# A new order of groups and engine steps, and more low halves on GpSimd

### Which function is being tuned?

```python
def xattn(q, kv):                       # 4 heads of 128, 750 context rows of 384
    qh, kh, vh = split_heads(q @ Wq.T), split_heads(kv @ Wk.T), split_heads(kv @ Wv.T)
    attn = softmax(qh @ kh.T * 128 ** -0.5)
    return merge_heads(attn @ vh) @ Wo.T + bo

def act_quant(x):                       # per row
    scale = 127.0 / clip(max(abs(x)), EPS)
    return clip(round(x * scale), -128, 127) / scale

def weight_quant(w):                    # ternary, one scale per matrix
    scale = 1.0 / clip(mean(abs(w)), EPS)
    return clip(round(w * scale), -1, 1) / scale

def ffn(x):                             # 512 -> 2048 -> 512
    g = act_quant(x) @ weight_quant(w_gate).T
    u = act_quant(x) @ weight_quant(w_up).T
    h = square(relu(g)) * u
    return act_quant(h) @ weight_quant(w_down).T

x = x + xattn(layernorm(x), ctx)        # x: 16 x 224 x 512, ctx: 16 x 750 x 384
x = x + ffn(layernorm(x))
```

### What does the change do?

SEQ is reordered in the first two thirds (among others, the third value group of the first entry comes ahead of the query group, and the first key group of the second entry ahead of two transposes), nearly every step of PLAN has a new place, and some go to the other engine. ScalarE rounds three weight pieces in place of six and quantises nine chunks in place of eleven. GPSIMD_STEPS has six steps in place of one: context pieces 0 and 2 of the second entry and the low halves of the four output weight pieces. The work of TensorE is the same.

```diff
--- before.py
+++ after.py
@@ -81,18 +81,19 @@
 
 
 SEQ = [
-    ("K", 0, 0), ("K", 0, 1), ("K", 0, 2), ("K", 0, 3), ("V", 0, 0), ("XT", 0, 0), ("XT", 0, 1), ("V", 0, 1),
-    ("Q", 0, 0), ("V", 0, 2), ("S", 0, 0, 0), ("S", 0, 0, 1), ("S", 0, 1, 0), ("S", 0, 1, 1), ("Q", 0, 1),
-    ("T", 0, 0, 0), ("T", 0, 0, 1), ("S", 0, 2, 0), ("S", 0, 2, 1), ("PV", 0, 0), ("T", 0, 1, 0), ("T", 0, 1, 1),
-    ("K", 1, 0), ("WS", 0), ("K", 1, 1), ("PV", 0, 1), ("XT", 1, 0), ("XT", 1, 1), ("S", 0, 3, 0), ("S", 0, 3, 1),
-    ("Q", 1, 0), ("Q", 1, 1), ("T", 0, 2, 0), ("T", 0, 2, 1), ("S", 1, 0, 0), ("S", 1, 0, 1), ("PV", 0, 2),
-    ("T", 0, 3, 0), ("T", 0, 3, 1), ("S", 1, 1, 0), ("S", 1, 1, 1), ("K", 1, 2), ("PV", 0, 3), ("T", 1, 0, 0),
-    ("S", 1, 2, 0), ("T", 1, 0, 1), ("V", 1, 0), ("O", 0, 0), ("WS", 1), ("S", 1, 2, 1), ("O", 0, 1), ("V", 1, 1),
-    ("V", 1, 2), ("K", 1, 3), ("PV", 1, 0), ("T", 1, 1, 0), ("T", 1, 1, 1), ("S", 1, 3, 0), ("S", 1, 3, 1),
-    ("PV", 1, 1), ("T", 1, 2, 0), ("T", 1, 2, 1), ("PV", 1, 2), ("T", 1, 3, 0), ("T", 1, 3, 1), ("WS", 2), ("PV", 1, 3),
-    ("XQ", 0), ("XQ", 1), ("O", 1, 0), ("O", 1, 1), ("G", 0, 0), ("G", 0, 1), ("G", 0, 2), ("XQ", 2), ("G", 0, 3),
-    ("G", 1, 0), ("XQ", 3), ("G", 1, 1), ("G", 1, 2), ("G", 1, 3), ("G", 2, 0), ("G", 2, 1), ("G", 2, 2), ("G", 2, 3),
-    ("G", 3, 0), ("G", 3, 1), ("D", 0), ("D", 1), ("HT", 3, 0), ("HT", 3, 1), ("D", 2), ("D", 3)]
+    ("K", 0, 0), ("K", 0, 1), ("K", 0, 2), ("K", 0, 3), ("V", 0, 0), ("V", 0, 1), ("XT", 0, 0), ("XT", 0, 1),
+    ("V", 0, 2), ("Q", 0, 0), ("S", 0, 0, 0), ("S", 0, 0, 1), ("S", 0, 1, 0), ("S", 0, 1, 1), ("Q", 0, 1),
+    ("T", 0, 0, 0), ("T", 0, 0, 1), ("S", 0, 2, 0), ("S", 0, 2, 1), ("PV", 0, 0), ("K", 1, 0), ("T", 0, 1, 0),
+    ("T", 0, 1, 1), ("K", 1, 1), ("WS", 0), ("PV", 0, 1), ("XT", 1, 0), ("XT", 1, 1), ("S", 0, 3, 0),
+    ("S", 0, 3, 1), ("Q", 1, 0), ("Q", 1, 1), ("T", 0, 2, 0), ("T", 0, 2, 1), ("S", 1, 0, 0), ("S", 1, 0, 1),
+    ("PV", 0, 2), ("K", 1, 2), ("T", 0, 3, 0), ("T", 0, 3, 1), ("S", 1, 1, 0), ("S", 1, 1, 1), ("PV", 0, 3),
+    ("V", 1, 0), ("T", 1, 0, 0), ("T", 1, 0, 1), ("O", 0, 0), ("S", 1, 2, 0), ("WS", 1), ("S", 1, 2, 1),
+    ("O", 0, 1), ("V", 1, 1), ("V", 1, 2), ("K", 1, 3), ("PV", 1, 0), ("T", 1, 1, 0), ("T", 1, 1, 1),
+    ("S", 1, 3, 0), ("S", 1, 3, 1), ("PV", 1, 1), ("T", 1, 2, 0), ("T", 1, 2, 1), ("PV", 1, 2), ("T", 1, 3, 0),
+    ("T", 1, 3, 1), ("WS", 2), ("PV", 1, 3), ("XQ", 0), ("XQ", 1), ("O", 1, 0), ("O", 1, 1), ("G", 0, 0),
+    ("G", 0, 1), ("G", 0, 2), ("XQ", 2), ("G", 0, 3), ("XQ", 3), ("G", 1, 0), ("G", 1, 1), ("G", 1, 2), ("G", 1, 3),
+    ("G", 2, 0), ("G", 2, 1), ("G", 2, 2), ("G", 2, 3), ("G", 3, 0), ("G", 3, 1), ("D", 0), ("D", 1), ("HT", 3, 0),
+    ("HT", 3, 1), ("D", 2), ("D", 3)]
 AT = {u: j for j, u in enumerate(SEQ)}
 SPLITS = [u for u in SEQ if u[0] in SPLIT]
 OUTS = [u for u in SEQ if u[0] == "O"]
@@ -165,95 +166,94 @@
 
 PLAN = {
     "scalar": {
-        ("K", 0, 0): [("high", "V", 0), ("high", "V", 1), ("high", "V", 2)],
-        ("K", 0, 3): [("guess", LN1[0])],
-        ("V", 0, 0): [("high", "Q", 3), ("high", "Q", 1), ("high", "Q", 2), ("high", "Q", 0)],
-        ("XT", 0, 1): [("high", "O", 3)],
-        ("V", 0, 1): [("sum", GATE, 0)],
-        ("Q", 0, 0): [("sum", GATE, 1), ("high", "O", 0)],
-        ("S", 0, 0, 0): [("sum", GATE, 2)],
-        ("Q", 0, 1): [("kv", 1, 0)],
-        ("S", 0, 2, 0): [("kv", 1, 1), ("normalise", 0, 1, 0), ("kv", 1, 2)],
-        ("T", 0, 1, 1): [("sum", GATE, 3), ("guess", LN1[1])],
-        ("PV", 0, 1): [("normalise", 0, 2, 1), ("high", "O", 2)],
-        ("S", 0, 3, 0): [("round", GATE, 0)],
-        ("Q", 1, 1): [("round", GATE, 2), ("high", "O", 1)],
-        ("S", 1, 0, 0): [("sum", UP, 0)],
-        ("S", 1, 1, 0): [("sum", UP, 1)],
-        ("S", 1, 1, 1): [("normalise", 1, 0, 0)],
-        ("PV", 0, 3): [("normalise", 1, 0, 1)],
-        ("T", 1, 0, 0): [("sum", UP, 2)],
-        ("S", 1, 2, 0): [("sum", UP, 3)],
-        ("S", 1, 2, 1): [("round", UP, 2)],
-        ("O", 0, 1): [("round", UP, 1)],
-        ("V", 1, 1): [("cut", GATE, 0)],
+        ("K", 0, 0): [("high", "V", 1), ("high", "V", 0)],
+        ("K", 0, 3): [("high", "V", 2), ("high", "Q", 2), ("high", "Q", 3), ("guess", LN1[0])],
+        ("V", 0, 0): [("high", "Q", 0)],
+        ("V", 0, 1): [("high", "O", 1), ("high", "O", 0), ("high", "Q", 1)],
+        ("XT", 0, 0): [("sum", GATE, 0)],
+        ("V", 0, 2): [("sum", GATE, 1)],
+        ("S", 0, 0, 0): [("high", "O", 2), ("sum", GATE, 2)],
+        ("Q", 0, 1): [("normalise", 0, 1, 0)],
+        ("S", 0, 2, 0): [("kv", 1, 0), ("kv", 1, 1), ("kv", 1, 2)],
+        ("S", 0, 2, 1): [("high", "O", 3)],
+        ("PV", 0, 0): [("guess", LN1[1])],
+        ("T", 0, 1, 1): [("sum", GATE, 3)],
+        ("PV", 0, 1): [("normalise", 0, 2, 0)],
+        ("Q", 1, 1): [("normalise", 0, 2, 1)],
+        ("PV", 0, 2): [("sum", UP, 0)],
+        ("S", 1, 1, 0): [("sum", UP, 1), ("sum", UP, 2)],
+        ("O", 0, 0): [("sum", UP, 3)],
+        ("WS", 1): [("round", UP, 0), ("normalise", 1, 1, 1), ("normalise", 1, 1, 0)],
+        ("O", 0, 1): [("cut", GATE, 1), ("guess", LN2[0])],
         ("V", 1, 2): [("sum", DOWN, 0)],
-        ("K", 1, 3): [("guess", LN2[0]), ("sum", DOWN, 1)],
+        ("K", 1, 3): [("sum", DOWN, 1)],
         ("S", 1, 3, 0): [("sum", DOWN, 2)],
         ("PV", 1, 2): [("normalise", 1, 3, 0), ("sum", DOWN, 3)],
-        ("PV", 1, 3): [("cut", UP, 2)],
-        ("XQ", 1): [("round", DOWN, 2)],
-        ("G", 0, 0): [("round", DOWN, 3), ("cut", DOWN, 2), ("guess", LN2[1])],
+        ("PV", 1, 3): [("cut", UP, 1)],
+        ("XQ", 0): [("round", DOWN, 2)],
+        ("XQ", 1): [("round", DOWN, 3)],
+        ("O", 1, 1): [("cut", DOWN, 0)],
+        ("G", 0, 0): [("guess", LN2[1])],
         ("G", 1, 2): [("quantise", 0, 0)],
-        ("G", 1, 3): [("quantise", 0, 2)],
-        ("G", 2, 2): [("quantise", 1, 0), ("quantise", 1, 3)],
-        ("G", 3, 0): [("quantise", 1, 2), ("quantise", 1, 1)],
-        ("HT", 3, 0): [("quantise", 2, 3)],
-        ("D", 2): [("quantise", 2, 2), ("quantise", 2, 1), ("quantise", 3, 0), ("quantise", 3, 1)],
-        ("D", 3): [("convert", 3, 1)]},
+        ("G", 2, 0): [("quantise", 0, 2), ("quantise", 0, 3)],
+        ("G", 2, 2): [("quantise", 1, 2)],
+        ("G", 3, 0): [("quantise", 1, 1), ("quantise", 1, 0)],
+        ("D", 1): [("quantise", 2, 3), ("quantise", 2, 1)],
+        ("D", 3): [("quantise", 3, 0)]},
     "vector": {
-        ("K", 0, 0): [("low", "V", 1), ("low", "V", 0), ("low", "V", 2), ("stats", LN1[0], 0)],
-        ("K", 0, 1): [("stats", LN1[0], 1)],
-        ("K", 0, 2): [("newton", LN1[0])],
-        ("K", 0, 3): [("apply", 0, 0), ("apply", 0, 1)],
-        ("V", 0, 0): [("low", "Q", 0), ("low", "Q", 1), ("low", "Q", 2), ("low", "Q", 3)],
+        ("K", 0, 0): [("low", "V", 0), ("low", "V", 1)],
+        ("K", 0, 2): [("stats", LN1[0], 0), ("low", "V", 2), ("stats", LN1[0], 1), ("newton", LN1[0])],
+        ("V", 0, 0): [("low", "Q", 2)],
+        ("V", 0, 1): [("apply", 0, 0), ("apply", 0, 1), ("low", "Q", 0), ("low", "Q", 3)],
+        ("XT", 0, 0): [("low", "Q", 1)],
         ("S", 0, 1, 1): [("inverse", 0, 0, 0)],
-        ("Q", 0, 1): [("inverse", 0, 0, 1), ("normalise", 0, 0, 0), ("normalise", 0, 0, 1), ("stats", LN1[1], 0)],
-        ("T", 0, 0, 0): [("inverse", 0, 1, 0)],
-        ("S", 0, 2, 1): [("inverse", 0, 1, 1)],
-        ("PV", 0, 0): [("normalise", 0, 1, 1), ("low", "kv", 1), ("low", "kv", 2)],
-        ("T", 0, 1, 0): [("stats", LN1[1], 1)],
-        ("T", 0, 1, 1): [("newton", LN1[1]), ("apply", 1, 0)],
-        ("K", 1, 0): [("inverse", 0, 2, 0), ("low", "O", 3)],
-        ("K", 1, 1): [("apply", 1, 1), ("inverse", 0, 2, 1)],
-        ("PV", 0, 1): [("normalise", 0, 2, 0)],
-        ("Q", 1, 0): [
-            ("inverse", 0, 3, 0), ("round", GATE, 1), ("round", GATE, 3), ("normalise", 0, 3, 0), ("low", "O", 2),
-            ("inverse", 0, 3, 1)],
-        ("PV", 0, 2): [("normalise", 0, 3, 1)],
-        ("T", 0, 3, 1): [("inverse", 1, 0, 0)],
-        ("S", 1, 1, 1): [("cut", GATE, 2)],
-        ("K", 1, 2): [("inverse", 1, 0, 1), ("low", "O", 0)],
-        ("PV", 0, 3): [("inverse", 1, 1, 0)],
-        ("T", 1, 0, 0): [("inverse", 1, 1, 1), ("normalise", 1, 1, 0)],
-        ("T", 1, 0, 1): [("low", "O", 1), ("inverse", 1, 2, 0)],
-        ("S", 1, 2, 1): [("round", UP, 3), ("round", UP, 0), ("normalise", 1, 2, 0)],
-        ("O", 0, 1): [
-            ("cut", GATE, 1), ("stats", LN2[0], 0), ("cut", UP, 0), ("inverse", 1, 2, 1), ("normalise", 1, 2, 1)],
-        ("V", 1, 1): [("stats", LN2[0], 1)],
-        ("V", 1, 2): [("cut", UP, 3), ("cut", GATE, 3)],
-        ("K", 1, 3): [("normalise", 1, 1, 1), ("centre", 0, 0), ("newton", LN2[0])],
-        ("PV", 1, 1): [("centre", 0, 1), ("inverse", 1, 3, 0), ("inverse", 1, 3, 1)],
+        ("Q", 0, 1): [
```

(56 more changed lines are left out.)

### What does the profiler show before the change?

One profiled execution on the slowest core, in us unless ns is written; L12 is line 12 of the kernel. 1 busy time (PEld: TensorE's weight loads), 2 busy tenths in 40 slices (PEclk: granted clock), 3 DMA queues, 4 the chain that ended last, 5 costly groups with the idle time before them and its releaser, 6 DMA issues.

```text
span 168.7 us, 2656 instructions; the slowest of 8 cores (166.7 to 168.7 us)
## 1 busy us (share of the span) xinstructions
PE 160.4 (95%) x997; PEld 123.1 (73%) x997; DVE 131.2 (78%) x262; ACT 127.6 (76%) x191; POOL 5.9 (3%) x14
## 2 busy tenths in 40 slices
PE   6999999999999999999999999978999999998992
PEld 2688888888798999989877889778864344443451
DVE  1356997259799899896669968889999999998831
ACT  4454898768996799999954797989896788896300
POOL 1000000000710000000000000030000000000000
PEclk9999999999999999999999999999999999999998
DMA  5899999999053009991000679924400121406812
GB/s 145 214 306 252 380 300 330 332 229 247 31 70 38 0 17 322 301 301 68 0 0 4 208 229 262 312 92 89 134 0 0 56 57 35 92 0 125 185 67 93
DMA packets 14204, 24.99 MB, mean 148 GB/s; under 512 B 7344, under 2 KB 7984, under 8 KB 12656
## 3 DMA queue, kind: packets, MB, share of 16 engines
q1 hardware_dynamic: 13600, 23.84, 49.2%
q0 software_dynamic: 512, 0.92, 3.7%
q10 hardware_dynamic: 80, 0.07, 0.1%
HBM read 21.41 MB, written 0.92 MB: 132 GB/s over the span
## 4 chain that ended last, share of the span: by engine, by line
PE 70%; ACT 10%; DVE 9%; DMA 7%; issue 3%; DVEq 0%
PE slot L1070 13%; PE slot L1243 7%; PE slot L1260 4%; DMA arrived<-in_wffn 4%; PE slot L1212 4%; PE slot L1342 3%; PE slot L1120 3%; DMA hqT<-hq 3%; PE slot L1220 3%; PE slot L1201 3%; PE slot L1224 2%; PE slot L1221 2%; ACT unused L716 2%; PE slot L1190 2%; PE slot L1207 2%
## 5 line engine op out<-in xcount | busy, mean ns | idle before, releaser
L716 ACT ACTIVATE unused<-arrived 128x2048 int8<-128x2048 f32 x12 | 23.0, 1915 | 3.0 <-DMA arrived<-in_wffn 3.0
L1243 PE MATMUL slot<-gate_cut,xqT 128*128 128x512 bf16 x48 | 18.2, 379 | 0.0
L1243 PE MATMUL slot<-up_cut,xqT 128*128 128x512 bf16 x48 | 18.2, 379 | 0.0
L1049 DVE TENSOR_TENSOR turned_lo<-slot,turned_hi 128x672 fp32r<-128x672 f32 (+1 forms) x20 | 15.5, 803 | 2.9 <-ACT turned_hi L800 2.8
L795 ACT ACTIVATE probs<-slot,negmax 112x750 f32<-112x750 f32 x16 | 14.1, 889 | 2.7 <-DVE negmax L1037 2.5
L1037 DVE TENSOR_REDUCE negmax<-slot 112x1 f32<-112x750 f32 x16 | 14.4, 928 | 0.0
L800 ACT ACTIVATE turned_hi<-slot 128x672 fp32r<-128x672 f32 (+1 forms) x20 | 13.1, 694 | 0.2 <-PE slot L1212 0.2
L1220 PE MATMUL slot<-turned_hi,v_lo 128*128 128x224 f32 x48 | 11.3, 278 | 1.6 <-ACT turned_hi L800 1.6
L1070 PE MATMUL slot<-wV_hi,kv_lo 128*128 128x512 f32 x30 | 11.9, 397 | 0.0
L1201 PE MATMUL slot<-k_lo,q_hi 128*112 128x512 f32 (+1 forms) x32 | 11.2, 349 | 0.8 <-issue 0.4
L1070 PE MATMUL slot<-wV_lo,kv_hi 128*128 128x512 f32 x30 | 11.7, 390 | 0.0
(11 more groups left out here) (158 smaller groups left out, 416.9 us busy)
## 6 DMA issues: line engine op xcount, KB each, us to landing
arrived<-in_wffn SPq DMA_DIRECT2D x12, 1024.0 KB, 10.8
kv_raw<-in_kvT SPq DMA_DIRECT2D x4, 375.0 KB, 7.8
wQ_raw<-in_wqT SPq DMA_DIRECT2D x1, 1024.0 KB, 11.6
wO_raw<-in_woT SPq DMA_DIRECT2D x1, 1024.0 KB, 14.8
xln<-in_x SPq DMA_DIRECT2D x2, 448.0 KB, 13.7
x<-in_x SPq DMA_DIRECT2D x2, 448.0 KB, 16.9
x<-in_bo POOLq DMA_DIRECT2D x4, 224.0 KB, 6.1
wK_raw<-in_wkT SPq DMA_DIRECT2D x3, 256.0 KB, 5.6
```

What stands on the lines that cost most here:

```text
L716: nc.scalar.activation(unused[:], arrived[:, p, :], ACT.Abs, accum_out=sums[:, m, p:p + 1])\
L1049: ins = nc.vector.tensor_tensor(lo, src, hi.bitcast(fp32), ALU.subtract)
L1243: last = nc.tensor.matmul(u[:, n * BANK:n * BANK + D], xqT[:, k, tile_rows(b)], side(m, k, a[0]), start=k == 0, stop=k == KD - 1)
```

### What were the times without the change?

| | before |
|---|---|
| median of 3 runs | 170.59 us (170.24 to 171.03) |
| span of the profiled execution | 168.7 us |
| TensorE matmuls busy | 160.4 us (95%) |
| VectorE busy | 131.2 us (78%) |
| ScalarE busy | 127.6 us (76%) |
| GpSimd busy | 5.9 us (3%) |
| granted TensorE clock, both dies | 0.999 of full speed |
| HBM read and written | 21.41 and 0.92 MB |

### What did the forecast say?

TensorE was taken to bound the kernel nearly everywhere, busy 160.4 of 168.7 us. Crediting a third of its 3.5 us idle inside the span, 1.2 us, and nothing else gave 169.4 us, range 167.3 to 171.4.

### Did it help?

New time over old: 1.016, so slower.

The changed kernel takes 173.68 us (median of 4 runs, 173.26 to 174.06), the kernel before 170.76 us beside it: a ratio of 1.016, with an interval of 1.0115 to 1.0206. It is slower by 2.9 us. The profiled execution has a span of 171.9 us, against 168.7 us.

What follows compares the result with a forecast made beforehand.

Steps and rivals of the forecast that it cites:

- On an idle engine: GpSimd's low halves: four weight pieces at an estimated 1.2 us each, some 8.5 us in all, well ahead of the output product.
- VectorE's total hardly moves: VectorE gets 3.8 us of rounding, loses four output weight low halves (4 x 0.68 us) and a 0.93 us context piece.
- ScalarE, 6 to 7 us lighter, fills high halves sooner: In the crowded stretch, ScalarE fills high halves and exponentials sooner; credited a third of 3.5 us idle, 1.2 us.
- Nothing for the rest of the order, whose waits merely move: The other reordering of groups and steps only moves TensorE's waits; credited nothing.
- The way to be slower: Third up piece rounded some 3 us later, down pieces land late, ScalarE's sums block high halves: 172.0 us; slower, 0.21.
- The last product stage's wait of 0.7 us, and the tail: Wait for converted hidden values; after 160 us TensorE busy 5.48 of 9.00, mostly last evictions and stores, which no reordering removes.

### Why was the prediction wrong?

The prediction was 169.4 us with a range of 167.3 to 171.4 us and 0.50 on faster; the kernel takes 173.68 us against 170.76 us.

**The main cause** of the loss is the four low halves of the output weights on GpSimd, at the place that the change gives them. They run for 5.3 us in a stretch where VectorE has the small steps of a layer norm (its Newton step among them) ahead of a key group's low half. Two steps of 0.16 us take 1.15 and 1.22 us, TensorE then stalls for 1.5 us (for the key group's half) and 0.4 us (for a transposed probability tile's), and on some of the cores its clock falls behind the stall to 1.2 GHz, for 1.6 us more. In a later comparison, all on one chip, with those four steps moved some 17 us later on the same engine and the first bias additions kept ahead of them, the kernel took 173.85 us where the changed one took 177.74 us and the kernel before 173.65 us; with the five halves back on VectorE at its idle places it took 173.78 us. By the ratios to the kernel before on that chip, the changed kernel stands at 1.0205 (1.0161 to 1.0248), the first edit at 0.9999 (0.9977 to 1.0021) and the second at 1.0013 (0.9988 to 1.0037): as far as the intervals can tell, either removes all of the loss.

Point by point:

- *"On an idle engine": GpSimd's 8.5 us of low halves were counted as free.* This is the step that failed: a term put at nothing, and it measured 1.9 us of TensorE's waits and 1.6 us of fallen clock. The price of the steps was right (1.33 us each against an estimate of 1.2, and 9.6 us in all with the stretch they suffer themselves), but it is paid on VectorE as well, whose steps ahead of the stall take 3.7 us longer, 2.3 us of it beside the four output weight halves. Put to GpSimd in the old order, the five halves cost about 1.2 us (174.58 against 173.40 us), though they take 3.6 us off VectorE.
- *VectorE's total hardly moves.* This missed too. Its busy time went from 131.2 to 136.0 us. With the five low halves back on VectorE, and GpSimd making one as before, it was 136.3 us, of which the five are 3.6 us; so its own work in the new plan, these five apart, is near 132.7 us, and the other 3.3 us are stretching, an estimate from these three figures.
- *ScalarE, 6 to 7 us lighter, fills high halves sooner: 1.2 us credited.* This failed as well. ScalarE did fall from 127.6 to 121.6 us, but the 1.6 us that TensorE waits for its high halves are the same before and after, and in every experiment but one, which has 1.5 us. They are two waits, 0.91 and 0.73 us on core 5 before and after alike. In each, ScalarE copies two transposed tiles, 0.7 us each, one after the other as TensorE finishes them, and TensorE has next to nothing in its list between (at most two tiny products of a weight's mean, 0.30 us). That reads as the length of a chain, which less load elsewhere doesn't shorten. ScalarE's 9.43 busy of 10 us in that stretch had looked like a queue.
- *Nothing for the rest of the order, whose waits merely move.* This held: without GpSimd's interference at the Newton step the new order stands at 1.0013 and 0.9999 of the old one. It brings a wait of 0.7 us for a value group's half and sheds two of 0.4 us. That ScalarE's lighter load has no effect in that total belongs to the point above.
- *The way to be slower: the third up piece is rounded late, the down pieces land late, 172.0 us.* The direction was right, the cause was not. The last up piece was indeed rounded later, done at 104.3 us against 96.6 us (2.8 us of this is the delay of the whole stage), yet ScalarE's waits for weight pieces fell from 3.0 to 1.3 us. That the time came out slower, as this way had it, was luck and not its mechanism.
- *The last product stage's wait of 0.7 us, and the tail, which no reordering removes.* They stayed: the wait is 0.5 us on the slowest core (0.5 to 0.6 on all), and in the last 9 us of the span TensorE is busy for 5.77 us, against 5.71 before.

The clock's share is shown within one execution of the changed kernel: the cores with the stall alone take 169.2 to 169.7 us, the cores with the stall and the fall of the clock 171.4 to 171.9 us, and the slower group sets the time. What decides which cores are met stays open; core 4, which was met, and core 5, which was not, had the same two waits, 1.53 and 0.41 us.

### What carries over to other kernels?

Work on an idle engine isn't free when it holds up a busy one: ahead of moving element-wise work from VectorE to GpSimd, list what VectorE does in the same microseconds, and place the work beside steps that read PSUM, which kept their time here (0.86 us for a turned half, 0.89 us for a maximum). A tiny VectorE step can take as long as the GpSimd step beside it (1.2 us in place of 0.16), so many short steps in a chain are what such work hits hardest. Before an engine's lighter load is credited, check that the wait it ends is a queue and not the latency of the last step of a chain; and when a step is moved, see what follows it in the new order, and what is issued behind it (here bias DMAs that had been early; moved in among the weight loads, they went with a kernel of 1.025 times the time).

### What did the runs show of the hardware?

- The normalisation of 112x750 in SBUF, a step with one tensor input, is stretched by GpSimd (0.60 to 1.31 and 1.81 us), while the layer norm's statistics, also with one SBUF input, are not (0.68 us both times).
- GpSimd suffers as well: two context pieces took 4.28 us together, where one alone took 1.80. In the old order with five halves on GpSimd, one output weight half took 2.45 us, where others took 1.28, while the context piece that VectorE made beside it kept its 0.93 us: the engine that waits can be either.
- Behind waits of 1.5 and 0.4 us, with two tiny products between, the granted clock fell to its lower level, 1.2 GHz, on four of eight cores, and stayed at 2.4 GHz on the other four. At the lower level, matmuls of 224 columns start every 0.21 us, not every 0.11.
- The same kernel differs between comparisons: the kernel before took 170.76 us in the first, at a mean clock of 0.997 to 1.000 in its profiled execution, and 173.40 and 173.65 us in the two later ones, on two chips that differ from each other. Whether the chip or the occasion makes the difference from the first is not shown. In the execution of the old order with five halves on GpSimd the granted clock was 0.81 from 15 to 30 us and again near 105 us. The change's ratio was 1.016 in the first comparison and 1.0205 in the last.
